# Window maxima from one overlapping reduction, and softmax scalars kept in PSUM

## What was changed

One reduction now reads the 256 scores as three overlapping stretches of 128, at distance 64, and yields the window maxima directly; the block maxima, the operation that paired them, and its semaphore are gone. The window maxima, the maxima with their addends and the reciprocals lie in the half of the scores' PSUM bank that later takes the transposed probabilities, instead of in SBUF. The bias of the exponentials, the sums and the weights stay in SBUF.

```diff
-        blk_max, win_max, max_k, neg_max = [sb(n, [P, w]) for n, w in (("blk_max", 4), ("win_max", 3), ("max_k", 3),
-                                                                       ("neg_max", 3))]
-        sums, recips, weights = [sb(n, [P, 2]) for n in ("sums", "recips", "weights")]
+
+        win_max, max_k, recips = [probT[:, at:at + w] for at, w in ((0, 3), (8, 3), (16, 2))]
+        windows = bass.AP(tensor=scores.tensor, offset=scores.offset, ap=[scores.ap[0], [HALF, 3], [1, P]])
+        neg_max = sb("neg_max", [P, 3])
+        sums, weights = [sb(n, [P, 2]) for n in ("sums", "weights")]
...
                         dve.wait_ge(s_made, t + 1)
-                        dve.reduce_max(blk_max[:], scores.rearrange("p (b k) -> p b k", k=HALF),
-                                       AX_X).then_inc(blk_made, 1)
-                        dve.wait_ge(blk_made, t + 1)
-                        dve.tensor_tensor(win_max[:], blk_max[:, 0:3], blk_max[:, 1:4], ALU.max).then_inc(win_made, 1)
+                        dve.reduce_max(win_max, windows, AX_X).then_inc(win_made, 1)
                         dve.wait_ge(win_made, t + 1)
-                        dve.tensor_scalar(max_k[:], win_max[:], kap[:, t:t + 1], kap_c[:], ALU.add,
+                        dve.tensor_scalar(max_k, win_max, kap[:, t:t + 1], kap_c[:], ALU.add,
                                           ALU.add).then_inc(maxk_made, 1)
                         dve.wait_ge(maxk_made, t + 1)
                         dve.wait_ge(kap_scaled, t + 1)
-                        dve.tensor_scalar(neg_max[:], max_k[:], -SCALE, kap_s[:, t:t + 1], ALU.mult,
+                        dve.tensor_scalar(neg_max[:], max_k, -SCALE, kap_s[:, t:t + 1], ALU.mult,
                                           ALU.add).then_inc(neg_made, 1)
...
                         dve.wait_ge(exp_made, t + 1)
-                        dve.reciprocal(recips[:], sums[:]).then_inc(recip_made, 1)
+                        dve.reciprocal(recips, sums[:]).then_inc(recip_made, 1)
                         dve.wait_ge(recip_made, t + 1)
-                        dve.tensor_tensor(weights[:], recips[:], share[:, edge, :], ALU.mult).then_inc(weight_made, 1)
+                        dve.tensor_tensor(weights[:], recips, share[:, edge, :], ALU.mult).then_inc(weight_made, 1)
```

More of the change, by code:

```diff
@@ L185, in adaln_block_program @@
             sem(n) for n in ("x2_made", "st2_made", "mv2_made", "ve2_made", "n2_made", "out_made")]
-        blk_made, win_made, maxk_made, neg_made, recip_made, weight_made, proba_made, prob_made = [
-            sem(n) for n in ("blk_made", "win_made", "maxk_made", "neg_made", "recip_made", "weight_made",
+        win_made, maxk_made, neg_made, recip_made, weight_made, proba_made, prob_made = [
+            sem(n) for n in ("win_made", "maxk_made", "neg_made", "recip_made", "weight_made",
                              "proba_made", "prob_made")]
```

## The computation

```python
starts = _window_starts(S, WINDOW)          # 0, 64, 128, ...; WINDOW = 128
idx = starts[:, None] + np.arange(WINDOW)[None, :]
qw, kw, vw = q[:, idx], k[:, idx], v[:, idx]
scores = jnp.einsum('bwqd,bwkd->bwqk', qw, kw) / np.sqrt(HEAD_DIM)
attn = jax.nn.softmax(scores, axis=-1)
out_w = jnp.einsum('bwqk,bwkd->bwqd', attn, vw)
out = jnp.zeros((B, S, D), x.dtype).at[:, flat_idx].add(out_w.reshape(B, -1, D))
out = out / counts[None, :, None]
...
h = _layernorm(x, axis=-1) * (1 + ca) + sa
x = x + ga * _L0_attn_ref(h, ...)
h = _layernorm(x, axis=-1) * (1 + cb) + sb
x = x + gb * _L0_ffn_ref(h, ...)
```

## Baseline

| what | value |
|---|---|
| median of 3 runs | 294.24 us (292.89 to 295.08) |
| the profiled execution | 293.61 us, span 291.8 us on its slowest core |
| busy: PE, DVE, ACT, POOL | 249.3, 242.7, 144.4, 126.2 us |
| chain that ended last, by engine | DVE 42%, PE 35%, ACT 9% |
| blk_max, 16 times | mean 422 ns |
| win_max, 16 times | mean 647 ns (0.85 to 0.89 us in the last three steps) |
| max_k, 16 times | mean 834 ns (286 at least, 1225 at most) |
| neg_max, 16 times | mean 595 ns (228 at least, 1210 at most) |
| recips, 16 times | mean 165 ns |
| weights, 16 times | mean 974 ns |
| exponentials, 64 times | mean 356 ns |

### Profiler output for the unedited kernel

One profiled execution on the slowest core, in us unless ns is written; L12 is line 12 of the kernel. 1 busy time (PEld: TensorE's weight loads), 2 busy tenths in 40 slices (PEclk: granted clock), 3 DMA queues, 4 the chain that ended last, 5 costly groups with the idle time before them and its releaser, 6 DMA issues.

```text
span 291.8 us, 3915 instructions; the slowest of 8 cores (289.6 to 291.8 us)
## 1 busy us (share of the span) xinstructions
PE 249.3 (85%) x1244; PEld 203.0 (70%) x1244; DVE 242.7 (83%) x544; ACT 144.4 (49%) x388; POOL 126.2 (43%) x126
## 2 busy tenths in 40 slices
PE   7992979991898389989797979799999997988885
PEld 6781756670776268868686868688888885776674
DVE  2587799999899878989898989888887887887774
ACT  3642855891345337637373636484345445436332
POOL 1021244696085818271625344363532523632551
PEclk9997799997599969999999999999999999999999
DMA  6999949900610010100010001001001000100012
GB/s 148 265 316 297 288 134 259 274 16 13 202 36 3 1 36 0 38 1 36 0 39 0 36 0 38 10 27 39 0 36 38 0 36 0 38 37 0 36 39 72
DMA packets 10680, 21.07 MB, mean 72 GB/s; under 512 B 1294, under 2 KB 1550, under 8 KB 10660
## 3 DMA queue, kind: packets, MB, share of 16 engines
q1 hardware_dynamic: 10372, 20.82, 23.5%
q10 hardware_dynamic: 288, 0.01, 0.1%
HBM read 16.63 MB, written 4.19 MB: 71 GB/s over the span
## 4 chain that ended last, share of the span: by engine, by line
DVE 42%; PE 35%; ACT 9%; DMA 5%; SPq 4%; issue 4%; POOL 0%; DVEq 0%; ACTq 0%
DVE stage L810 7%; ACT soft L746 5%; DMA x_sb<-wv_wo 5%; DVE weights L1036 4%; DVE max_k L1018 3%; DVE win_max L1016 3%; DVE neg_max L1022 3%; DVE uT L925 2%; DVE junk L985 2%; PE bank_t L516 2%; PE bank_o L308 2%; DVE soft L1040 2%; DVE soft L1042 2%; PE bank_s L308 2%; PE bank_s L493 2%
## 5 line engine op out<-in xcount | busy, mean ns | idle before, releaser
L575 ACT ACTIVATE h<-bank_t,modc 128x128 f32<-128x128 f32 x116 | 43.5, 457 | 14.4 <-PE bank_t L320 11.7
L746 ACT ACTIVATE soft<-bank_s,neg_max 64x128 f32<-64x128 f32 x64 | 22.6, 356 | 42.3 <-DVE neg_max L1022 42.1
L1076 POOL TENSOR_TENSOR h2T<-h,h2T 128x512 fp32r<-128x512 f32 (+1 forms) x16 | 19.6, 1228 | 45.7 <-ACT h2T L567 45.7
L1076 POOL TENSOR_TENSOR hT<-h,hT 128x512 fp32r<-128x512 f32 (+1 forms) x20 | 25.3, 1273 | 24.8 <-ACT hT L567 24.8
L810 DVE CUSTOM_DVE_ANT_0 stage<-stage,r_row 128x512 f32<-128x512 f32 x24 | 27.0, 1178 | 0.9 <-DMA stage<-wmodT 0.9
L308 PE MATMUL bank_v<-vo_w,hT 128*128 128x512 f32 x68 | 26.7, 392 | 0.0
L309 PE MATMUL bank_v<-vo_w,hT 128*128 128x512 f32 x68 | 26.7, 392 | 0.0
L310 PE MATMUL bank_v<-vo_w,hT 128*128 128x512 f32 x68 | 26.5, 389 | 0.0
L308 PE MATMUL bank_s<-hT,uT 128*128 128x256 f32 x64 | 19.4, 303 | 7.1 <-DVE uT L925 7.1
L1080 POOL TENSOR_TENSOR rstd<-ve,minus_half 128x1 f32<-128x1 f32 x12 | 7.7, 646 | 40.0 <-DVE ve L771 40.0
L567 ACT ACTIVATE pT<-bank_s 128x256 fp32r<-128x256 f32 x16 | 6.1, 384 | 38.0 <-PE bank_s L493 38.0
(11 more groups left out here) (262 smaller groups left out, 763.9 us busy)
## 6 DMA issues: line engine op xcount, KB each, us to landing
stage<-wmodT SPq DMA_DIRECT2D x6, 1024.0 KB, 9.4
x_sb<-x SPq DMA_DIRECT2D x16, 256.0 KB, 6.2
out<-x_sb SPq DMA_DIRECT2D x15, 256.0 KB, 2.0
x_sb<-wv_wo SPq DMA_DIRECT2D x4, 512.0 KB, 13.9
x_sb<-wq_wk SPq DMA_DIRECT2D x3, 512.0 KB, 8.4
stage<-wT SPq DMA_DIRECT2D x1, 1024.0 KB, 10.2
x_sb<-wq_wk SPq DMA_DIRECT2D x2, 256.0 KB, 3.5
r_row<-bo SPq DMA_DIRECT2D x1, 256.0 KB, 8.1
```

The source lines that it names most:

```text
L575: last = act.activation(dst[:, k, :], src[:, chunk(k)], ACT.Identity, bias=modc[:, bias, k:k + 1], scale=modc[:, scale, k:k + 1])
L746: last = act.activation(dst[rows, keys], scores[rows, keys], ACT.Exp, bias=neg_max[rows, half + w:half + w + 1], scale=SCALE, accum_out=su ...
L1076: return pool.tensor_tensor(dst, src, high.bitcast(F32), ALU.subtract)
```

## On the chip

Run time went down by 7.2%.

The changed kernel takes 273.32 us (272.31 to 273.60, 4 runs) where the one before takes 294.12 us in the same comparison (292.89 to 295.08). The ratio is 0.928, with an interval of 0.925 to 0.931: 20.8 us less, against a forecast of 12 and outside the range of 277 to 288. In some executions cores run at a lower granted clock and take longer; times given here are of executions without this, and traces and spans are of cores whose mean granted clock is over 0.94.

A forecast was written before the change was run, and what follows sets the result against it. TensorE was taken to be held up by VectorE's softmax chain, whose small operations wait for GpSimd. Gains of 7.2, 2.5 and 2.4 us sum to 12.1: 294.2 less 12.1 is 282 us, 8 times in 10 between 277 and 288.

The forecast's parts named there:

- PSUM operands escape the wait: VectorE's softmax chain: operations with a PSUM operand do not wait for GpSimd; max_k and neg_max fall from 1.2 to about 0.25 us.
- The way to a slower kernel: Softmax chain: SBUF scalar operands and neg_max stay caught, waits move on, maximum costs 2 us more: 296 us; slower chance 0.02.
- The middle steps: Five steps where TensorE idles about 3 us in 27 over two steps: gain capped at 1.45 each, 7.2 us.
- The first three steps: Steps ahead of the middle ones: 2.5 us gained, as the 6.2 us wait comes mostly from set-up work.
- The last steps: Last three steps, only win_max slow: 0.92 less 0.13 gives 0.8 us each, 2.4 us.
- the weights were counted as nothing: Softmax chain: weights, 1.0 us, becomes short, but the next operation waits for the same GpSimd pass, so no gain.

## Looking back

### Why the prediction was right on the mechanism and 8.7 us short in size

**The main cause.** VectorE's chain of tiny softmax operations waited inside its operations for GpSimd's passes over SBUF, and TensorE waited for that chain. Values that stand in PSUM take the operations that read them out of this wait. With the place alone changed, block maxima and pairing kept, the kernel took 278.0 us where it had taken 293.3: 15.4 of 20.8 us. With the overlapping reduction alone, all small values in SBUF, it took 286.5 (one run). With GpSimd's two additions in each step cut to one column, and VectorE's work untouched, the old kernel took 276.4 (one run), and there the whole change brought only 5.7 us more, to 270.7.

**That PSUM operands escape the wait: right.** In a middle step the shifted maxima and the bias took 1.23 and 1.20 us before, each to the end of a GpSimd pass, and 0.29 and 0.22 after, in the middle of one. Their scalar operands and the bias itself stayed in SBUF and did no harm. The way to a slower kernel that the forecast named, that the wait would only move to the next operation, was half true: the operation that scales the exponentials went from a mean of 538 to 838 ns and the normalisation behind the chain from 661 to 1085, but in the middle steps TensorE no longer waited for them. The Trainium skill, page "SBUF — State Buffer", section "Who interferes with whom", says that a VectorE instruction with two SBUF inputs contends with a GpSimd instruction that reads SBUF, and that tensor_scalar can contend through its two-port modes. The traces agree: the pairing with two SBUF inputs and a PSUM output took 0.93 us under a pass, the weights with one input in PSUM 0.16. The Trainium skill, page "VectorE: DVE Perf Modes", section "Why PSUM operands drop a tier", says that a PSUM operand rules out the mode that takes both SBUF read ports. The traces agree: 0.29 and 0.22 us in the middle of a pass.

**The middle steps, forecast at 1.45 us each, 7.2 in all: right in kind, small by 1.3.** TensorE's pace is the floor, as forecast: 12.14 us a step, with TensorE busy throughout, and 12.13 or 12.14 as well with the place alone changed and with GpSimd's additions cut. The steps had taken 13.84, so each gave 1.70 us, five of them 8.5. The idle time shown understates a wait: the last matmul ahead of it started at 157.46 us and the transposes behind it at 159.34, 1.88 us apart, where matmuls at full pace start 0.23 apart. That is 1.65 us lost, but idle time, counted from the end of the last matmul's 0.39 us, says 1.50. The timeline of TensorE in the kernel before shows the two:

```profile
157.23 0.39 PE L309 MATMUL bank_x<-hT,m_w 128*128 128x512 f32 x1
157.46 0.39 PE L310 MATMUL bank_x<-hT,m_w 128*128 128x512 f32 x1
159.34 0.44 PE L493 MATMUL bank_s<-ident,soft 128*128 128x128 f32 x2 [1.50 <-DVE soft L1042]
```

**The first three steps, forecast at 2.5 us: this is the step that failed.** The forecast took TensorE's longest wait, 6.2 us, for one that comes mostly from set-up work and that the change would hardly shorten. These steps gave 7.0 us, 4.85 of them in the second (16.59 to 11.74). There six operations of the chain had each lasted to the end of a pass or a little beyond, 6.55 us together, where they take 1.75 when free. The first three, 2.79 us, met passes that GpSimd runs in every step; the weights and the two large operations of the probabilities, 3.76 us, met three passes of set-up work that it ran one behind the other just then. The set-up work was there, but it acted through the chain. Holding those three passes back until the probabilities were made, with nothing else changed, took the wait from 6.2 to 3.4 us, the step to 13.62 and the kernel from 293.3 to 290.5 us. The change reached the same operations from the other side: with the bias made 1.14 us after the start of the first reduction instead of 3.31, the probabilities were finished at 97.1 us, as the first of the three passes had only begun at 96.8. The timeline of this very step shows it. With 7.0 in place of 2.5 the sum would have been 16.6 us and the time 277.6 us, just inside the range; the other terms were too small as well.

**TensorE's clock in that step.** Before, TensorE had stood idle for 6.2 us up to 103.56 us, and its granted clock was 0.50 (1.2 GHz) from 103.5 to 107.5 us; after the change it is 1.00 (2.4 GHz) in the whole step. The step gained nothing on balance behind the probabilities: from their end to the next tile's maxima it is 7.58 us before and 7.65 after, so the gain lies ahead of their end (9.01 to 4.09 us from the first reduction on). That does not make the clock worthless: in this stretch of the kernel after VectorE is busy 7.65 of 7.80 us, with two normalisations of 1.50 and 1.34 us that take 0.54 when free, and these may take back what the faster matmuls give. No run separates the two.

**The last steps, forecast at 0.8 us in each of three, 2.4 in all: small by 2.0.** They gave 1.45, 1.04 and 1.03, and 0.9 more came behind the last tile's maxima, which the forecast left out. In two of the three the size was missed because the weights were counted as nothing: before, they and the operation behind them took 1.03 and 0.35 us, after, 0.16 and 0.96, which is 0.26 less. Where the further 0.4 us of the first comes from is open. With the reciprocals alone back in SBUF each late step took 0.24 us more and the kernel 276.2 us (one run), 2.9 more.

### What to carry to other kernels

A three-element operation that takes a microsecond in one step and 0.2 us in another is waiting inside itself: set its long records beside GpSimd's passes. Where both inputs, or the input of a tensor_scalar, lie in SBUF beside a busy GpSimd, put the small intermediate values of a critical chain in spare PSUM columns, or move GpSimd's passes out of its way. Before a long wait is put down to set-up work, read the timeline of that very step, and size a wait of TensorE from start to start of its matmuls and not by the idle time.

### What the runs showed of the hardware that was not expected

A TensorE that is shown as busy throughout need not be at its floor. Three late steps took 28.30 us in the kernel after, TensorE busy in 28.17 of them. In the kernel before with GpSimd's two additions cut to one column, three late steps took 27.3 us, as this window of it shows (length, busy and instructions by engine):

```profile
229.00:256.30 27.30, 27.30 (x145) 22.89 (x145) 20.52 (x61) 14.19 (x45) 7.45 (x14) 1.00 0.08 30
```

Both hold 145 matmuls. In the kernel after, TensorE still waits a little for the chain, and its busy time hides this:

```profile
246.59 0.48 DVE L1041 SCALAR_TENSOR_TENSOR soft<-soft,weights 128x256 f32<-128x256 f32 x1
246.72 0.39 PE L312 MATMUL bank_o<-ff_w,h2T 128*128 128x512 f32 x1
247.13 0.20 PEld L495 LDWEIGHTS bank_s<-ident,soft 128*128 128x128 f32 x2 [0.44 <-DVE soft L1041]
```

The transposes start 0.41 us behind the matmul ahead of them, just as the probabilities are finished (247.07). With GpSimd's additions cut the same two starts lie 0.23 us apart.

Not every small operation on SBUF is caught. In the kernel before the reciprocals, read from SBUF and written to it, took 0.17 us in the middle of a pass, and in the kernel after a one-element tensor_scalar took 0.15:

```profile
157.08 1.28 POOL L1188 TENSOR_TENSOR x_sb<-x_sb,r_row 128x512 f32<-128x512 f32 x1
157.16 0.17 DVE L1034 RECIPROCAL recips<-sums 128x2 f32<-128x2 f32 x1 [0.68 <-ACT soft L746]
```

```profile
142.12 1.30 POOL L1075 TENSOR_TENSOR hT<-h,hT 128x512 fp32r<-128x512 f32 x1
142.79 0.15 DVE L773 TENSOR_SCALAR ve<-mv 128x1 f32<-128x1 f32 x1
```

Caught were, in these traces, operations with two tensor inputs in SBUF and tensor_scalar on three elements or more.

The catch may also work the other way. GpSimd's split pass that began at 96.79 us, 0.16 us after VectorE's last operation of the chain had begun, is shown with 1.47 us where the same pass took 1.26 before: it may have waited for that operation. No run here isolates it.
